# Two Hadamard stages of w2 summed in PSUM between score heads, features and first splits reordered, and products with v in one visit

**Profiler page.** How to read it: one execution, slowest core, us unless ns; L and a number is a source line. 1 busy time by engine, 2 the same in 40 slices (tenths; PEclk the granted TensorE clock), 3 DMA queues, 4 the chain that set the end, 5 groups by cost and what they waited for, 6 DMA issues and landing times.

```text
span 233.8 us, 4039 instructions
## 1 busy us (share of the span) xinstructions
PE 194.1 (83%) x1444; PEld 164.6 (70%) x1444; DVE 164.2 (70%) x345; ACT 98.1 (42%) x196; POOL 93.8 (40%) x79
## 2 busy tenths in 40 slices
PE   0496658869867699999996999999689999959894
PEld 0386547635556599977984989678589976649892
DVE  6677596549999877197799774569988364954432
ACT  2463212579510324787003356870124677122321
POOL 8611999455001598245014932530112142112232
PEclk9998867999999799999999999999999999999999
DMA  6967810003410000032400000225000100000101
GB/s 216 406 209 149 217 42 0 3 3 103 123 54 0 0 3 7 4 94 59 125 0 0 3 6 1 79 77 171 0 0 6 48 0 4 0 1 0 49 0 45
DMA packets 12672, 13.47 MB, mean 58 GB/s; under 512 B 1420, under 2 KB 12012, under 8 KB 12652
## 3 DMA queue, kind: packets, MB, share of 16 engines
q1 hardware_dynamic: 11468, 12.10, 17.5%
q10 hardware_dynamic: 1184, 1.12, 1.7%
HBM read 5.64 MB, written 1.05 MB: 29 GB/s over the span
## 4 chain that ended last, share of the span: by engine, by line
PE 36%; issue 23%; POOL 17%; DVE 16%; DMA 3%; ACT 2%; ACTq 1%; POOLq 1%; SPq 0%; DVEq 0%
PE score_bank L1037 4%; POOL w_lo L568 4%; DVE rowmax_pad L655 4%; PE down_bank L1059 4%; POOL hid_lo L550 4%; PE exp_bank L1037 3%; PE exp_bank L946 3%; PE score_bank L928 3%; DMA narrow_raw<-in_wkT 3%; DVE wide_raw L249 3%; PE misc_bank L996 2%; PE score_bank L1041 2%; PE down_bank L1063 2%; POOL wide_raw L556 2%; POOL wide_raw L241 2%
## 5 line engine op out<-in xcount | busy, mean ns | idle before, releaser
L550 POOL TENSOR_TENSOR hid_lo<-wide_raw,hid_hi 128x256 fp32r<-128x256 f32 x32 | 25.0, 783 | 63.9 <-ACT hid_hi L414 60.4
L655 DVE TENSOR_REDUCE rowmax_pad<-score_bank 128x2 f32<-128x512 f32 x64 | 42.9, 685 | 10.5 <-PE score_bank L928 10.5
L381 ACT ACTIVATE prob<-exp_bank 128x512 f32<-128x512 f32 x64 | 37.8, 600 | 15.3 <-PE exp_bank L946 15.0
L928 PE MATMUL score_bank<-k_stack,q_stack 128*128 128x256 f32 x128 | 31.4, 339 | 14.1 <-DVE rowmax_pad L655 13.0
L928 PEld LDWEIGHTS score_bank<-k_stack,q_stack 128*128 128x128 f32 x128 | 21.8, 206 | 19.0 <-DVE rowmax_pad L655 12.8
L946 PE MATMUL exp_bank<-q_stack,k_stack 128*128 128x256 f32 x128 | 28.5, 306 | 2.5 <-DMA q_stack<-nmT_lo 1.3
L946 PEld LDWEIGHTS exp_bank<-q_stack,k_stack 128*128 128x128 f32 x128 | 19.2, 189 | 13.9 <-issue 8.2
L763 DVE SCALAR_TENSOR_TENSOR wide_raw<-wide_raw,score_bank 128x256 f32<-128x256 f32 x16 | 6.7, 418 | 23.0 <-ACT wide_raw L408 23.0
L531 POOL TENSOR_TENSOR roped<-prod 128x512 f32<-128x512 f32 x6 | 7.6, 1267 | 34.1 <-DVE prod L666 34.0
L1059 PE MATMUL down_bank<-w_hi,hid_hi 128*128 128x256 f32 x64 | 17.5, 296 | 1.4 <-ACT hid_hi L414 1.4
L1015 PE MATMUL pv_bank<-wo,att 128*128 128x256 f32 x64 | 16.3, 382 | 1.7 <-DVE att L748 1.7
(11 more groups left out here) (132 smaller groups left out, 504.1 us busy)
## 6 DMA issues: line engine op xcount, KB each, us to landing
q_stack<-part_hi SPq DMA_DIRECT2D x16, 128.0 KB
k_stack<-part_hi SPq DMA_DIRECT2D x14, 128.0 KB
xs<-in_x SPq DMA_DIRECT2D x4, 256.0 KB, 4.5
wide_raw<-in_w1T SPq DMA_DIRECT2D x1, 1024.0 KB, 8.5
wide_raw<-in_w3T SPq DMA_DIRECT2D x1, 1024.0 KB, 10.6
prob<-in_w2T SPq DMA_DIRECT2D x1, 1024.0 KB, 13.1
q_stack<-part_lo SPq DMA_DIRECT2D x8, 128.0 KB
out_y<-xs SPq DMA_DIRECT2D x8, 128.0 KB, 1.9
```

Of the source, the lines that this page charges most:

```text
L381: act.activation(prob[:, h % 8], exp_bank[h % 2][:], ACT.Exp, scale=SCALE).then_inc(prob_s, 1)
L550: pool.tensor_tensor(hid_lo[:, n % 3, :], ffn_work[n % 3], hid_hi[:, n % 3, :].bitcast(F32), ALU.subtract).then_inc(hid_lo_s, 1)
L655: dve.tensor_reduce(rowmax[:, h, :], score_bank[h % 2][:], AX.X, ALU.max).then_inc(rowmax_s, 1)
L928: mm = pe.matmul(bank[:, tt, :], q_stack[:, h, tt * P:tt * P + P], k_stack[:, h, :], start=True, stop=True)
```

**Old kernel.**

| | us |
|---|---|
| median of 3 runs | 236.76 |
| lowest and highest | 235.04, 237.07 |
| the profiled execution | 235.63 |
| its span, first to last instruction | 233.8 |
| TensorE busy in it | 194.1 (83%) |
| VectorE busy | 164.2 (70%) |
| ScalarE busy | 98.1 (42%) |
| GpSimd busy | 93.8 (40%) |
| its mean granted TensorE clock | 0.969 of full |

**Reference program.**

```
def attn(h, Wq, Wk, Wv, Wo, gate):
    q, k, v = h @ Wq.T, h @ Wk.T, h @ Wv.T
    q, k = q * cos + rotate_half(q) * sin, k * cos + rotate_half(k) * sin
    k_feat, q_feat = elu(k) + 1, elu(q) + 1              # per head
    memory, norm = k_feat^T v, k_feat.sum(rows)
    mem_out = (q_feat @ memory) / (q_feat . norm)
    attn = softmax(q k^T / 4) @ v
    return (g * mem_out + (1 - g) * attn) @ Wo.T         # g = sigmoid(gate)

def ffn(x, W1, W2, W3):                                  # 1024 hidden
    return fwht(silu(x @ W1.T) * (x @ W3.T)) @ W2.T      # Walsh-Hadamard over 1024, / 32

x = x + attn(layernorm(x), ...)
x = x + ffn(layernorm(x), ...)
```

**Modification.**

1. *Hadamard.* The constants get a second, negated Hadamard matrix. Instead of a product a chunk, `hadamard` now runs in 16 steps of two products each, and each of eight outputs is a sum of four chunks in PSUM, with a sign picked by the matrix. So two of the three butterfly stages are in the sums. Steps 0 to 3 stand after score heads 2 and 3, the others one after each head 4 to 15. VectorE's stages go; the one left is done by GpSimd in two halves, around `negative_part`. Two evacuations stand before the loop on ScalarE. w2_hi waits for 4 butterfly operations instead of 10.
2. *w2_lo* moves on GpSimd from round 1 to the end of round 0.
3. *Start.* The identity is loaded apart, the other constants behind w_v; ScalarE evacuates the first transposes before it splits w_k and w_v.
4. *Features of block 0* stand ahead of the first two maxima on VectorE, and `exp_elu` ahead of the evacuation of block 1's v on ScalarE.
5. *Products with v:* both key tiles of groups 0 to 2 in one visit, at `h % 4` of 1.

```diff
-            if s == 0:
-                engine.wait_ge(had_sb, 4)
-                engine.wait_ge(w3_lo_s, 4)
-                for k, op in enumerate((ALU.add, ALU.subtract)):
-                    engine.tensor_tensor(w2_b[:, 4 * k:4 * k + 4, :], w2_half[0], w2_half[1], op).then_inc(fly, 1)
-                return
-            engine.wait_ge(fly, 2 if s == 1 else 6)
...
+            engine.wait_ge(had_sb, 2 * s + 2)
+            engine.wait_ge(w3_lo_s, 4)
+            i, out_v = (v.rearrange("p (u i) n -> p u i n", i=2) for v in (w2_half[s], w2_b[:, 4 * s:4 * s + 4, :]))
+            for k, op in enumerate((ALU.add, ALU.subtract)):
+                engine.tensor_tensor(out_v[:, :, k], i[:, :, 0], i[:, :, 1], op).then_inc(fly, 1)
...
-            act.dma_start(cst[:], const).then_inc(const_in, 16)
+            act.dma_start(ident, const[:, 0:P]).then_inc(ident_in, 16)
             act.dma_start(wqkv_raw[:, 2], wvT.rearrange("(c p) n -> p c n", p=P)).then_inc(wqkv_in[2], 16)
+            act.dma_start(cst[:, P:], const[:, P:]).then_inc(const_in, 16)
...
+            split_wqkv(0)
             evac_hT(0)
+            split_wqkv(1)
+            split_wqkv(2)
...
             split_parts(0, 1)
+            exp_elu(0)
             evac_v(1)
-            exp_elu(0)
+            evac_hadamard(0)
             evac_kfT(0)
+            evac_hadamard(1)
...
-                    for u in range(4):
+                    for u in range(2, 4):
                         evac_hadamard(u)
...
+                if r == 0:
+                    butterfly(pool, 0)
                 if has(r + 1):
                     negative_part(r + 1)
                 if r == 0:
-                    butterfly(pool, 0)
+                    butterfly(pool, 1)
...
             first_negative_part()
+            features(0)
             row_maxima(0, (0, 1))
...
+            def hadamard(step):
+                u, k, a = step // 4, step // 2 % 2, step % 2
...
+                bank = claim(had_bank[u % 2]) if step % 4 == 0 else had_bank[u % 2]
+                for b in range(2):
+                    flip = (a & u // 2) ^ (b & u % 2)
+                    mm = pe.matmul(bank[:, k, :], had[flip], w2_in_raw[:, 4 * a + 2 * b + k, :],
+                                   start=(step % 4 == 0 and b == 0), stop=(a == 1 and b == 1), skip_group_check=True)
...
-                    if has(r) and h >= 5 and h % 4 in (1, 2):
-                        product_v(r, h // 4 - 1, h % 4 - 1)
+                    if has(r) and h >= 5 and h % 4 == 1:
+                        for tt in range(TT):
+                            product_v(r, h // 4 - 1, tt)
```

48 lines of the change are left out of this document (18 added, 30 removed).

**Forecast.** VectorE's maxima were taken to bound score stages, TensorE the shifted stages of blocks 1 to 3. +0.05 up to block 1's start and -1.8 for products with v gave -1.75, from 236.76 to 235.0 us; range 232.4 to 237.4.

**Effect.** The kernel now needs 1.1% less time.

| | before | after |
|---|---|---|
| median of 4 runs each, us | 236.91 | 235.41 |
| lowest and highest | 235.04, 238.52 | 232.86, 237.54 |
| the profiled execution | 235.63 | 234.01 |
| its span | 233.8 | 232.1 |
| its mean granted TensorE clock | 0.969 | 0.978 |

The ratio after to before is 0.989, with a 95% interval of 0.984 to 0.994, taken over fast executions alone, of which the changed kernel has two; the medians of all four give 0.994. That is a gain of 1.1% by the one and of 0.6% by the other. Forecast were 235.0 us, and for the profiled execution a span of 232.05 and a time of 233.9. The scatter is wide and goes with the clock: the four runs of the changed kernel lie between 232.86 us at a mean granted clock of 0.985 and 237.54 us at 0.956.

What follows compares the result with a forecast made beforehand.

Steps and rivals of the forecast that it cites:

- Start, -0.8: First transposes: evacuation ahead of the w_k and w_v splits lets projections begin at about 9.5 instead of 10.30, -0.8 us.
- The bound of 0: Start: no gain if TensorE's clock rises at the same moment as before or VectorE becomes late; other bound -0.9.
- Features, +0.4: Block 0's score stage: features ahead of the first maxima delay score head 2, +0.4 us, between 0 and +0.9.
- A wait inside the new stage: Sign that the prediction is wrong: TensorE waits inside block 0's new score stage.
- Hadamard products, +1.35: Block 0's score stage, head 2 to last pair: 17.8 us instead of 16.4, +1.35, bounds +0.5 to +2.5.
- rival 3: Block 0's new score stage: TensorE's clock falls and stays, 0.9 us more a head, 241.3 at seven heads; chance 0.12.
- Shifted stage of block 0, -0.25: Block 0's shifted stage: head 7, ahead of the loads that set its length, comes about 0.25 us earlier.
- Butterflies -1.75: Block 1's score stage: with butterflies off VectorE, the third combine starts 6.85 after head 0 instead of 8.62, -1.75 us.
- w2_lo +1.1: Block 1's third combine on VectorE: its small product waits for GpSimd's w2_lo to end, +1.1 us, bounds 0 to +2.2.
- Both tiles in one visit, -1.8: Shifted stages: TensorE saves 1.0 us a block; block 1 passes on 1.0, blocks 2 and 3 0.4 each, -1.8.
- Rival 1: w2_lo does not catch the small product and all blocks pass on the whole 1.0: 232.7 us; chance 0.26.
- Rival 2: Gap between heads starves ScalarE, only 0.3 a block left, score stage toward its upper bounds: 236.8 us; chance 0.16.

Runs made afterwards that it cites:

- the improved version: Changed kernel with w2_lo back in round 1, block 0's features in their old place, FFN chunk 6's tanh one exponential earlier: 232.07 us, ratio 0.986.
- the one with fillers: Changed kernel with w2_lo and features put back, FFN chunk 6's tanh one exponential earlier, plus useless products in TensorE's waits: 231.46 us, ratio 0.983.
- the quarters: Changed kernel with w2_lo at its new place in four GpSimd operations of 512 instead of one of 2048: 236.21 us, one execution.
- tanh early: Changed kernel with the tanh of FFN chunk 6 ahead of exponential 12 on ScalarE instead of behind it: 234.40 us, ratio 0.994.
- 0.995 (with fillers): Changed kernel with useless products, read by nothing, on TensorE ahead of places where it waits: 234.26 us, ratio 0.995.

**Why the prediction was right, and where its terms were off.**

The sum was -1.75 on the span; it came out as -1.7. It is made of +0.05 up to the start of block 1 and -1.8 for the products with v; by the stages it was -0.2 and -1.5. The terms did not all hold, and that the sum met so well is in part luck.

**Start, -0.8: right in place, less in worth.** First projections at 9.49, forecast 9.5. But what it gains isn't fixed. In the three kernels with the old order, ScalarE stands behind the load of w_k, and projections begin at 9.84, 10.30 and 10.67; in all eleven profiles with the new order at 9.48 or 9.49. Then the products lie 0.21 us apart until some moment, after which they lie 0.115 apart. That moment was 14.3 before and 13.7 after; with the first product at the same place as after it was about 15.5 in the improved version and 12.8 in the one with fillers. So S0 lies between 23.07 and 24.48 in those eleven (mean 23.7), against 24.16 to 24.23 with the old order: about 0.5 arrives. The bound of 0, "if TensorE's clock rises at the same moment as before", was the right thing to fear.

**Features, +0.4: mis-sized.** I allowed about 1.0 us of waiting; the operation started at 23.34 and took 2.33, 1.15 more than alone, nearly a whole split of 1.27. Score head 2 started at 26.33 for a forecast of 25.95: 0.15 of that by the hold, and 0.17 because the minima ended at 22.22 for 22.05, since of the start's 0.8 only 0.62 had arrived there. With the start's shift at S0, 0.78, the term is +0.75, and the operation moved back shows 0.8 to 1.0. Score head 2 did wait, 0.73. A wait inside the new stage was named as a sign of being wrong; this one is what the +0.4 stood for.

**Hadamard products, +1.35: right.** From head 2 to the last pair 17.73 us, forecast 17.8; pitch 1.10 as forecast. Alone the part gave S0 to T0 +1.09. T0 lay at +1.29 for a forecast of +0.95, by the features.

**The clock of the new score stage** (rival 3) went the other way: 1.00 throughout. Windows of the kernel before there:

```profile
27.00:30.00 3.00, 0.51 (x3) 0.30 (x2) 2.37 (x3) 1.10 (x2) 3.00 (x3) 1.00 0.69 208
30.00:33.00 3.00, 1.66 (x7) 1.45 (x8) 3.00 (x6) 0.00 (x0) 3.00 (x3) 0.73 0.19 44
33.00:36.00 3.00, 2.60 (x12) 2.33 (x11) 2.98 (x5) 1.23 (x2) 2.85 (x3) 0.50 0.01 3
```

TensorE had worked 0.51 of 3.00 us before the clock fell, in the waits for loads and maxima; after, products fill this place and the clock stays; that the one brings the other is argued. The wait of 0.73 ahead of head 2 did not bring it down.

**Shifted stage of block 0, -0.25: mis-sized, -0.56, and for a reason that was left out.** I gave it only the earlier head 7, since the loads behind that head set its length. The products with v alone shorten it by 0.88, the Hadamard part alone by 1.23, and the improved version has -1.50 at a clock of 1.00. The rows at its end tell why. Before, VectorE, then TensorE:

```profile
59.28 0.68 DVE L643 TENSOR_TENSOR hT_lo<-misc_bank,hT_hi 128x512 fp32r<-128x512 f32 x1
...
59.43 0.51 PE L946 MATMUL exp_bank<-q_stack,k_stack 128*128 128x256 f32 x2
60.11 0.63 PE L975 MATMUL misc_bank<-cst,feat 128*128 128x128 f32 x4 [0.17 <-DVE hT_lo L643]
```

and with the Hadamard part alone:

```profile
56.24 0.69 DVE L640 TENSOR_TENSOR hT_lo<-misc_bank,hT_hi 128x512 fp32r<-128x512 f32 x1
...
60.44 0.51 PE L939 MATMUL exp_bank<-q_stack,k_stack 128*128 128x256 f32 x2
60.79 0.60 PE L968 MATMUL misc_bank<-cst,feat 128*128 128x128 f32 x4
61.15 0.71 PE L921 MATMUL score_bank<-k_stack,q_stack 128*128 128x256 f32 x4
```

Both reach the last shifted head 11.4 behind X0. From there to S1 it is 1.95 before and 0.71 with the Hadamard part alone: the whole 1.23 lies in this end. Before, `hT_lo`, which stood between VectorE's butterflies, held TensorE for 0.17, and a load for 0.65 more; with the products with v alone the wait for `hT_lo` is 0.68, and there is none for the load. In the ten kernels without the butterflies on VectorE there is neither. So the freed VectorE acts one stage before the third combine, where the sum looked for it. It ends the first of the two waits. What ended the second isn't shown: the load is issued 9.5 behind X0 in both, and came 3.85 behind its issue before and at most 2.57 with the Hadamard part alone. After lost part of the gain to a clock of 0.87, which stands nowhere in my sum. T0 came 0.34 later than forecast and this stage was 0.31 shorter, so S1 at 62.09 for a forecast of 62.1 is two errors that met: luck.

**Butterflies -1.75, w2_lo +1.1: right.** The third combine at 69.03, forecast 68.95; its product 1.08 long, so a hold of 0.9 for a forecast of 1.1. The page SBUF — State Buffer of the Trainium skill (Who interferes with whom) says that a VectorE instruction with two SBUF inputs contends with a GpSimd instruction that reads SBUF, and calls the shared port pair an exclusive lock; that it is held for a whole instruction it says of another kind of VectorE instruction. The trace agrees, and shows the whole instruction for this kind too: the product ended at 70.81 beside 70.79, and in the quarters with the third of them. Features and w2_lo are the same hold, and it is the costliest thing in the change: with both put back and tanh early, the kernel is faster than after.

**Both tiles in one visit, -1.8: right in each block.** Visit 1.00 as forecast. Block 1 -0.94 + 0.03 (forecast -1.0), block 2 -0.81 + 0.52 = -0.29 (-0.4), block 3 -0.33 (-0.4). Within its stage the gate of chunk 6 is 0.26 earlier in block 2 (12.65 behind X2 instead of 12.91) and 0.24 in block 3, forecast 0.4, and that is about what arrives in each. That the chain through ScalarE gives back the rest was argued before; moving tanh showed it for block 2, in the score stage behind it. For block 3 it stays argued, as the clock of the tail covers it. In block 1 VectorE's wait at 115.46 fell to 0.80 and did not close.

**Rival 1** had w2_lo's hold and the give-back at nothing; the rows refute both. **Rival 2** had the gap starve ScalarE; it waited 0.80 before the pair of exponentials at 103.81, where before it waited 0.37 and 0.40, so nothing was added.

What stays open is the size of the gain in runs. Three kernels near to the changed one, with twelve runs each, have 0.996 (w2_lo back), 0.994 (tanh early) and 0.995 (with fillers), all at or above the upper end of the changed kernel's own interval of 0.984 to 0.994 from fewer runs. The forecast, 235.0 for 236.76, is a ratio of 0.9926. So the true gain may be nearer to 0.5% than to 1.1%, and which edit holds how much of it is known for the stages, not for the medians.

**What to carry to other kernels.**

Work put into an engine's waits is nearly free only as long as the waits last; here the 10.4 us of products cost about as much as the 7 us of VectorE that they replaced, and the regrouping of the products with v held nearly all of the gain in the span. Before a long GpSimd operation with SBUF operands is moved, look at what VectorE does beside it: here even an operation of 8 columns waited for the end of the instruction under way. And when work leaves an engine, list everything that stood behind it there, not only the operation that the plan is about: here `hT_lo` stood behind the butterflies, and TensorE's wait for it was in no term. When an edit is worth less than 1%, judge it in the stage where it acts, over several kernels that share that stage, and not by the end of one execution.
